# A graph layer's scatter steps: thirteen ready values for six steps in place of packed words

### What is the reference?

```python
h = relu(layernorm(x))
msg = relu(h[src] + edge_attr)
p = msg @ W_fc.T + b_fc                      # one row for each edge
scores = p @ Q.T                             # 4 heads
w = exp(scores - segment_max(scores, dst)[dst])
alpha = w / max(segment_sum(w, dst)[dst], 1e-9)
pooled = stack([segment_sum(alpha[:, h:h+1] * p, dst) for h in range(4)], axis=1)
mean_p = segment_sum(p, dst) / max(deg, 1)
gate = softmax(mean_p @ Wg.T + bg)
out = x + sigmoid(einsum("nh,nht->nt", gate, pooled))
```

### What does the change do?

The table `path` gets 13 words for every six steps: six offsets into p, six offsets into PSUM (both already multiplied by the row length), and one count of clearings, that of the sixth step. TensorE uses them as they are. A turn of its loop is 12 steps in place of 24 and has two loads of 13 words. It waits for the clearings once in six steps in place of once in two, and for the spreads once in three steps in place of once in two. VectorE's building of the table, once, is changed to match.

```diff
-            def steps(s0, n):
+            p_rows = p_keep[:, :, :].rearrange("p t d -> p (t d)")
+
+            def steps(half, s0, k0, n):
                 _, words = nc.values_load_multi_w_load_instructions(
-                    path_of[:, bass.ds(s0 // 2, n // 2)], engines=[mybir.EngineType.PE], min_val=0,
-                    max_val=(1 << 31) - 1, skip_runtime_bounds_check_because=bound_by_shape)
+                    path_of[:, bass.ds(half * WORDS, WORDS)], engines=[mybir.EngineType.PE], min_val=0,
+                    max_val=(RING + STAGE) * T, skip_runtime_bounds_check_because=bound_by_shape)
+                pe.wait_ge(zeroed, words[2 * HALF] & 127)
                 for k in range(n):
-                    word = words[k // 2]
-                    if k % 2 == 0:
-                        pe.wait_ge(zeroed, (word >> 24) & 127)
-                    slot = nc.s_assert_within((word >> (12 * (k % 2))) & 255, 0, RING + STAGE - 1,
+                    if k % 3 == 0:
+                        pe.wait_ge(spread_ready, s0 + k0 + min(k + 3, n))
+                    p_at = nc.s_assert_within(words[k], 0, (RING + STAGE - 1) * T,
                                               skip_runtime_bounds_check_because=bound_by_shape)
-                    place = nc.s_assert_within((word >> (12 * (k % 2) + 8)) & 15, 0, POS - 1,
+                    place = nc.s_assert_within(words[HALF + k], 0, (POS - 1) * T,
                                                skip_runtime_bounds_check_because=bound_by_shape)
-                    if k % 2 == 0:
-                        pe.wait_ge(spread_ready, s0 + k + 2)
-                    nc.tensor.matmul(places[:, bass.ds(place * T, T)], spread[:, k % AHEAD, :], p_keep[:, bass.ds(slot, 1), :],
+                    nc.tensor.matmul(places[:, bass.ds(place, T)], spread[:, k0 + k, :], p_rows[:, bass.ds(p_at, T)],
                                      start=False, stop=True, skip_group_check=True).then_inc(stepped, 1)
 
             pe.wait_ge(wgt_ready, 1)
             pe.sem_inc(stepped, AHEAD)
             with pe.Fori(0, TURNS) as turn:
-                steps(turn * TURN, TURN)
-            steps(TURNS * TURN, STEPS - TURNS * TURN)
+                for h in range(2):
+                    steps(2 * turn + h, turn * AHEAD, h * HALF, HALF)
+            s0 = TURNS * AHEAD
+            steps(2 * TURNS, s0, 0, HALF)
+            steps(2 * TURNS + 1, s0, HALF, STEPS - s0 - HALF)
```

More of the change, by code:

```diff
@@ L65, in gnn_layer @@
     HALF = AHEAD // 2
-    TURN = 2 * AHEAD
-    TURNS = STEPS // TURN
+    TURNS = STEPS // AHEAD
     NEEDS = STEPS // HALF
-    PAIRS = STEPS // 2
+    WORDS = 2 * HALF + 1
+    HALVES = -(-STEPS // HALF)
     THREES = -(-(N // (GROUP * P)) // 3)
@@ L72, in gnn_layer @@
     SLOTS = POS // 4
-    assert STEPS % 2 == 0 and STEPS % HALF and HALF % 2 == 0 and STEPS + AHEAD < 1024 and GROUPS < 128 and POS <= 16
+    assert STEPS % HALF and HALF % 3 == 0 and STEPS + AHEAD < 1024 and GROUPS < 128 and POS <= 16
     assert all((j * 683) >> 13 == j // POS for j in range(NODES))
@@ L102, in gnn_layer @@
         ones = sb("ones", [P, P])
-        count_f = sb("count_f", [P, STEPS])
         step_tile = sb("step_tile", [P, STEPS])
@@ L121, in gnn_layer @@
         node_i = sb("node_i", [P, BLK], I32)
-        path = sb("path", [P, PAIRS], I32)
-        path_of = path[0:1, :]
+        path = sb("path", [P, HALVES, WORDS], I32)
+        path_of = path[0:1, :, :].rearrange("p t w -> p (t w)")
         few = sb("few", [P, 2 * P], I32)
@@ L151, in gnn_layer @@
         yout = arena[:, XS * GROUP * D:(XS + YS) * GROUP * D].rearrange("p (s q d) -> p s q d", s=YS, q=GROUP)
-        tail = p_keep[:, RING - 30:RING, :].rearrange("p t d -> p (t d)")
+        tail = p_keep[:, RING - 32:RING, :].rearrange("p t d -> p (t d)")
         o = 0
@@ L165, in gnn_layer @@
         step_node, floor_f, slot_f = (tail[:, o + n * STEPS:o + (n + 1) * STEPS] for n in range(3)); o += 3 * STEPS
+        count_f = tail[:, o:o + STEPS]; o += STEPS
         floor_i = tail[:, o:o + STEPS].bitcast(I32); o += STEPS
@@ L168, in gnn_layer @@
         src_f = tail[:, o:o + TP].rearrange("p (b e) -> p b e", b=BLK); o += TP
-        assert o <= 30 * T, o
-        src_i = p_keep[:, RING - 32, :].rearrange("p (b e) -> p b e", b=BLK).bitcast(I32)
-        dst_i = p_keep[:, RING - 31, :].rearrange("p (b e) -> p b e", b=BLK).bitcast(I32)
+        assert o <= 32 * T, o
+        src_i = p_keep[:, RING - 34, :].rearrange("p (b e) -> p b e", b=BLK).bitcast(I32)
+        dst_i = p_keep[:, RING - 33, :].rearrange("p (b e) -> p b e", b=BLK).bitcast(I32)
         pads_set = sem("pads_set")
@@ L322, in _ @@
             pool.memset(zero[:, :], 0.0).then_inc(const_set, 1)
+            pool.memset(path[0:1, HALVES - 1, :], GROUPS).then_inc(const_set, 1)
             pool.memset(logits[:, TILES - 1:TP, :], 0.0).then_inc(const_set, 1)
@@ L400, in tick @@
                                              bias=eps[:, 0:1]).then_inc(std_done, 1)
-            act.wait_ge(const_set, 7)
+            act.wait_ge(const_set, 8)
             stage1(act, tick)
@@ L506, in _ @@
         def _(pe):
-            pe.wait_ge(const_set, 7)
+            pe.wait_ge(const_set, 8)
             pe.wait_ge(src_f32, 1)
@@ L643, in _ @@
             v = nc.vector
-            dve.wait_ge(const_set, 7)
+            dve.wait_ge(const_set, 8)
             dve.wait_ge(src_in, 48)
@@ L694, in _ @@
             v.tensor_scalar(slot_f, step_tile[:, :], float(RING), -float(RING), ALU.is_ge, ALU.mult)
[L695 to L706, removed]
@@ L707, in _, with to_path @@
-            v.tensor_copy(low_i, low_f)
-            then(v.tensor_copy(high_i, high_f))
-            then(v.tensor_tensor(path_of, low_i[0:1], high_i[0:1], ALU.bitwise_or))
+            whole = NEEDS * HALF
+            def to_path(w0, values):
+                v.tensor_copy(path[0:1, 0:NEEDS, w0:w0 + HALF], values[0:1, 0:whole].rearrange("p (t w) -> p t w", w=HALF))
+                v.tensor_copy(path[0:1, NEEDS, w0:w0 + STEPS - whole], values[0:1, whole:STEPS])
+            then(v.tensor_scalar(floor_f, floor_f, float(T), None, ALU.mult))
@@ new lines, in _ @@
+            to_path(HALF, floor_f)
+            then(v.tensor_tensor(slot_f, slot_f, step_tile[:, :], ALU.add))
+            then(v.tensor_scalar(floor_f, step_tile[:, :], float(RING + SPILL), float(RING - SPILL), ALU.is_ge, ALU.mult))
+            then(v.tensor_tensor(slot_f, slot_f, floor_f, ALU.add))
+            then(v.tensor_scalar(slot_f, slot_f, float(T), None, ALU.mult))
+            to_path(0, slot_f)
+            need_f, need_i = floor_f[:, 0:NEEDS], floor_i[:, 0:NEEDS]
+            then(v.tensor_copy(need_i, step_node[:, HALF - 1:whole:HALF]))
@@ L710, in _ @@
+            then(v.tensor_scalar(need_i, need_i, 2, None, ALU.arith_shift_right))
+            then(v.tensor_copy(need_f, need_i))
+            then(v.tensor_scalar(path[0:1, 0:NEEDS, 2 * HALF], need_f[0:1], 1.0, None, ALU.add))
             v.tensor_scalar(needs_of[:, 0:NEEDS], step_tile[0:1, HALF - 1:HALF * NEEDS:HALF], 1.0, None, ALU.add)
@@ L927, in need @@
                 dve.wait_ge(p_ready, word)
-            with dve.Fori(0, STEPS // AHEAD) as turn:
+            with dve.Fori(0, TURNS) as turn:
                 for h in range(2):
@@ L932, in _ @@
                     spreads(turn * AHEAD, h * HALF, HALF)
-            s0 = STEPS // AHEAD * AHEAD
-            need(s0 // HALF)
+            s0 = TURNS * AHEAD
+            need(2 * TURNS)
             spreads(s0, 0, HALF)
```

### What does the profiler show before the change?

One profiled execution on the slowest core, in us unless ns is written; L12 is line 12 of the kernel. 1 busy time (PEld: TensorE's weight loads), 2 busy tenths in 40 slices (PEclk: granted clock), 3 DMA queues, 4 the chain that ended last, 5 costly groups with the idle time before them and its releaser, 6 DMA issues.

```text
span 921.6 us, 16696 instructions
## 1 busy us (share of the span) xinstructions
PE 674.5 (73%) x2436; PEld 411.7 (45%) x2437; DVE 535.2 (58%) x1877; ACT 385.4 (42%) x645; POOL 434.9 (47%) x358
## 2 busy tenths in 40 slices
PE   4387787787778778800048898878888888887883
PEld 3265565565565556600024344435444444444442
DVE  3886677667667666888964444444544443444440
ACT  0264445455455445500201234444545554554552
POOL 5365655656456455000002344545555665665663
PEclk9588979979789887955569999998999999998997
DMA  5154545545337666300023777887888988998894
GB/s 163 47 171 138 151 136 156 157 139 167 107 113 233 190 212 212 127 0 0 0 81 116 220 239 239 278 281 243 260 266 251 277 267 242 286 283 271 273 291 150
DMA packets 157314, 171.23 MB, mean 186 GB/s; under 512 B 8878, under 2 KB 151044, under 8 KB 157294
## 3 DMA queue, kind: packets, MB, share of 16 engines
q10 hardware_dynamic: 103168, 102.41, 35.7%
q1 hardware_dynamic: 44734, 42.99, 15.7%
q0 software_dynamic: 9392, 25.61, 9.1%
HBM read 111.39 MB, written 59.59 MB: 186 GB/s over the span
## 4 chain that ended last, share of the span: by engine, by line
PE 69%; DVE 13%; issue 9%; ACT 3%; another core or an unknown queue 2%; DVEq 1%; SPq 1%; POOL 0%; DMA 0%; POOLq 0%; ACTq 0%
PE bank L623 38%; PE bank L567 21%; PE bank L558 8%; DVE spread L922 2%; DVE arena L876 2%; ACT arena L389 1%; DVE arena L831 1%; DVE arena L836 1%; ACT arena L380 1%; DVE arena L900 1%; DVEq L922 1%; DVEq L926 1%; PE bank L536 0%; ACT arena L442 0%
## 5 line engine op out<-in xcount | busy, mean ns | idle before, releaser
L623 PE MATMUL bank<-p_keep,spread 128*128 x1172 | 371.9, 443 | 63.5 <-DVE spread L922 41.8
L351 POOL TENSOR_TENSOR arena<-arena 128x1024 f32<-128x1024 f32 x96 | 225.2, 2346 | 311.9 <-ACT arena L442 311.9
L922 DVE TENSOR_SCALAR spread<-bank,rel,wgt 128x128 f32<-128x128 f32 x586 | 195.6, 403 | 230.5 <-PE bank L623 229.0
L623 PEld LDWEIGHTS bank<-p_keep,spread 128*128 128x128 f32 x1172 | 195.2, 201 | 240.1 <-issue 230.8
L567 PE MATMUL bank<-w_all,arena 128*128 128x264 f32 (+1 forms) x784 | 244.0, 439 | 67.7 <-ACT arena L389 41.6
L333 POOL DMA_INDIRECT arena<-in_x_dram,idx_slot x196 | 190.1, 970 | 86.3 <-issue 55.2
L442 ACT ACTIVATE arena<-bank 128x1024 f32<-128x1024 f32 x97 | 99.4, 1024 | 249.3 <-PE bank L623 233.1
L567 PEld LDWEIGHTS bank<-w_all,arena 128*128 128x128 f32 (+1 forms) x784 | 151.6, 215 | 100.4 <-issue 41.0
L389 ACT ACTIVATE arena<-bank 128x256 f32<-128x256 f32 x196 | 74.9, 382 | 166.5 <-PE bank L558 122.2
L742 DVE TENSOR_TENSOR arena<-arena 128x256 f32<-128x256 f32 x196 | 81.6, 416 | 103.0 <-ACT arena L380 64.9
L380 ACT ACTIVATE arena<-arena,negmr,rstd 128x256 f32<-128x256 f32 x196 | 115.7, 591 | 1.1 <-DVE negmr L781 0.4
(11 more groups left out here) (158 smaller groups left out, 174.2 us busy)
## 6 DMA issues: line engine op xcount, KB each, us to landing
arena<-in_x_dram ACTq DMA_DIRECT2D x97, 512.0 KB, 4.7
out_dram<-arena ACTq DMA_DIRECT2D x97, 512.0 KB, 3.6
arena<-in_edge_attr_dram SPq DMA_DIRECT2D x48, 512.0 KB
p_spill<-p_keep SPq DMA_DIRECT2D x16, 512.0 KB
p_keep<-p_spill SPq DMA_DIRECT2D x64, 128.0 KB, 2.9
arena<-in_x_dram,idx_slot POOLq DMA_INDIRECT x196
arena<-in_edge_attr_dram SPq DMA_DIRECT2D x1, 384.0 KB
p_keep<-in_L_gnn_W_fc_dram SPq DMA_DIRECT2D x1, 256.0 KB
```

The source lines that it names most:

```text
L351: pool.tensor_tensor(yout[:, slot, :, :], yout[:, slot, :, :], xin[:, slot, :, :], ALU.add).then_inc(summed, 1)
L623: nc.tensor.matmul(places[:, bass.ds(place * T, T)], spread[:, k % AHEAD, :], p_keep[:, bass.ds(slot, 1), :], start=False, stop=True, skip ...
L922: v.tensor_scalar(spread[:, k, :], bank[:, 7, P:2 * P], rel[:, bass.ds(s0 + k, 1)], wgt[:, bass.ds(s0 + k, 1)], ALU.is_equal, ALU.mult).th ...
```

### How fast was the old version?

| what | before |
|---|---|
| time, median of 3 runs | 921.54 us (917.49 to 927.31) |
| the profiled execution's own time | 923.52 us |
| its span | 921.6 us |
| TensorE matmul busy | 674.5 us (73%) |
| VectorE busy | 535.2 us (58%) |
| ScalarE busy | 385.4 us (42%) |
| GpSimd busy | 434.9 us (47%) |
| mean DMA rate over the span | 186 GB/s |

### Faster or slower?

Run time went up by 6.6%.

The kernel became slower: 987.32 us (median of 10 runs, 982.23 to 992.06) against 927.19 us before (median of 10 runs, 917.49 to 934.41). The ratio is 1.066, with a 95% interval of 1.0617 to 1.0704. The profiled execution took 985.46 us with a span of 983.6 us, 62.0 us longer than the span before.

What follows compares the result with a forecast made beforehand. The prediction took TensorE's own instruction issue in the last stage as the bound: 24 steps go from 17.8 to 18.9 us, 24.4 times, 28 us more in all, giving 950 us, range 915 to 972 us.

Steps and rivals of the forecast that it cites:

- a load costs 1.21 us: Last stage, TensorE's loop: register loads, each of 13 words, go from one to four in 24 steps, priced 4 x 1.21 us.
- TensorE has no backlog to hide the loads: Last stage: added register loads and loop ends lie fully on the path, as TensorE has no issued work to cover them.
- the issue as the limit, 0.48 us a step: Last stage: TensorE's own instruction issue ends last; with unpacking nearly gone, the short distance between steps falls from 0.55 to about 0.48 us.
- the sum: Last stage, 24 steps: 17.8 us before, 18.9 us after; 1.1 to 1.2 us more, 24.4 times, 28 us in all.
- the unpacking: Last stage, TensorE: 2.5 register operations of 0.036 us a step, which the change makes nearly vanish.
- The forecast's way to the other side: Last stage: steps come down to 0.40 us, 24 steps take 17.0 us, kernel about 902 us; faster by over 1%: chance 0.2.
- The pace of the first stage: First stage: two products of 264 columns, four weight loads, take 0.75 us together, 0.375 each; the faster case comes near this.
- the wait that the profile of before gave to VectorE's spreads: Last stage, once in 24 steps: distance 2.60 us, 1.82 more than usual; the 12-word load, 1.21 us, fills most of it.

### Why was the prediction wrong?

The forecast was 950 us, 915 to 972 us, slower by some 28 us; the kernel takes 987.32 us and was 927.19 us in the same series.

The main cause of the measured time is where the table's rows start. With rows of 13 words, three of four register loads start off a multiple of 16 bytes; these take 3.10 us at the least and 4.16 us in the median, where the aligned ones take 1.10 and 1.11. With the rows 16 words apart and the same 13 words loaded, the kernel takes 829.69 us; with these rows moved by one word it takes 1020.9 us.

- **The step that failed: a load costs 1.21 us.** The forecast took the median of the old 12-word load for the new one and put four of them into 24 steps, 4.84 us. The loads of the changed kernel take 344.6 us over 98, 3.52 us each, 14.1 us in 24 steps. The old row of 48 bytes kept every load aligned, the new one of 52 does not; the old kernel with its table moved by one word shows the same cost on the same 25 loads (median 3.91 us, 996.03 us in all). Aligned loads would have been underpriced too: with the rows 16 words apart the 98 take 188.4 us, 1.92 each.
- **"TensorE has no backlog to hide the loads" failed as well, in the other direction.** The forecast kept the issue as the limit, 0.48 us a step. In fact the six address operations of a half of six steps start within 0.8 us (774.7 to 775.4 us in the trace after), and the half then runs with its matmuls 0.216 us apart, 0.43 us a step. So about half of it is still to run when the next load starts, and a load of 1.1 us hides behind it: behind the 25 aligned loads the gaps sum to 4.9 us. Behind the 73 others they sum to 148.5 us.
- **The clock was not in the sum.** The 1172 matmul records of the last stage cover 336.1 us in the changed kernel and 280.5 us with rows of 16 words, with the same work. The difference, 55.6 us, goes with the granted clock: it is 0.86 over the stage against 0.98, and 246 of the records take 631 to 634 ns in place of 379, against 32. A half behind a gap of 4 to 5 us takes 4.14 us in place of 2.46. The chip's two levels are 1.2 and 2.4 GHz, so a mean of 0.86 means that part of the stage ran at the lower one.
- **The sum, put right.** In 24 steps the forecast had 17.8 us before and 18.9 after; the last stage took 17.7 and 20.0. Over the stage, TensorE's idle time grew by 93.4 us (153.4 after 60.0) and the time that its matmul records cover fell by 35.8 us (336.1 after 371.9): 57.6 us more. From rows of 16 words to rows of 13 the stage grows by 151 us: 95 us of idle time (153.4 after 58.1) and 55.6 us of busy time.
- **That the direction was right was luck.** The forecast had the kernel slower because four loads at the old price outweigh the unpacking. With aligned rows the same four loads are mostly hidden, and the change makes the kernel 10% faster than before (ratio 0.8966, 0.8918 to 0.9015). It became slower by a cost that the forecast did not have.
- **The forecast's way to the other side had the pace nearly right.** It had the steps fall to 0.40 us and gave 902 us, but still paid for each load in full. With aligned rows the steps take 0.43 us and the kernel 829.69 us. (The pace of the first stage that stood beside it, 0.375 us a product, was read from weight loads; the matmuls of those products start 0.22 us apart, two to a product.)
- **What was right:** the wait that the profile of before gave to VectorE's spreads, at the turn of the loop, was the load. When the old table was moved by one word, with the spreads untouched, exactly that wait grew, from 45.1 to 108.3 us over the 24 turns.

That TensorE reads a misaligned row one word at a time, and an aligned one four at a time, would fit the minima: 13 x 0.238 = 3.10 us and 12 x 0.238 = 2.86 us (2.87 in the old kernel with its table moved), and four groups of 0.275 = 1.10 us, with three of 0.283 for the 0.85 us of 12 words. This is argued from the times, not shown. What stretches a load beyond its minimum stays open. In the trace after, the 20 of the 73 misaligned loads with the DMA engines busy for less than half of their time took 3.10 us in the median, and the 23 with a DMA share of 0.95 or more took 5.01, but no run set the DMA apart.

The Trainium skill, in "Runtime: NRT & Kernel Launch", section "Instruction fetch mechanics", puts a register load at about 200 ns a register even in bulk. It speaks of loads from device memory; here, from on-chip memory, the misaligned loads come near it (0.238 us a word at the least), and the aligned ones beat it (1.10 us for 13 words, 0.085 each).

### What carries over to other kernels?

When registers are loaded from a table inside a loop, let every row start on a multiple of 16 bytes and pad it if need be; three unused words a row were worth 158 us here (987.32 to 829.69). Before a load is priced by the median of another one, look at the address that each load starts from, and when its records are split by their number in the loop, a period in their durations points to the address. An engine that is fed faster also pays more for a gap: the long ones cost the idle time and then, mostly, a half of six steps at the lower clock. In the old kernel with its table moved, whose steps came 0.55 to 0.78 us apart, the clock was as low (0.85 over the stage, against 0.86 in the changed kernel), but the matmul records cover only 4.9 us more (376.8 after 371.9).

### What did the runs show of the hardware that was not expected?

- The bound is 16 bytes, no more and no less, as far as the changed kernel's own loads tell, with starts 52 bytes apart and counted from the start of the table. Loads that start an odd multiple of 16 bytes into it (numbers 4, 12, 20, ...) are as short as those at an even one, 1.10 us at the least; those 8 bytes off (2, 6, 10, ...) are as long as those 4 or 12 off, 3.10 us at the least.
- A load of one word takes 0.26 to 0.30 us at the least on other engines' queues of the changed kernel (count, min/median/max ns, first and last start in us):

```profile
L933 DVEq TENSOR_LOAD <-few x97: 299/402/1202, 480.3 to 956.3; - x97
...
L290 SPq TENSOR_LOAD <-few x64: 264/272/1235, 474.8 to 621.6; - x64
```

The Trainium skill, in "DMA: Bandwidth & Descriptors", section "Latency and other measured facts", gives about 600 ns as the floor of a `tensor_load`. These rows lie below it, and the measurement decides.
